# Attention by query halves: two key tiles of values per block, maxima read 1024 wide

### What is the reference?

```python
ct_q = x @ Wd_q_w + Wd_q_b
query = heads(ct_q @ Wu_q_w + Wu_q_b) + heads(_rope(ct_q @ Wq_r_w + Wq_r_b, cos, sin))
ct_kv = x @ Wd_kv_w + Wd_kv_b
key = heads(ct_kv @ Wu_k_w + Wu_k_b) + heads(_rope(x @ Wk_r_w + Wk_r_b, cos, sin))
value = heads(ct_kv @ Wu_v_w + Wu_v_b)
attn = jnp.einsum('bhqd,bhkd->bhqk', query, key) / scale
attn = jax.nn.softmax(attn, axis=-1)
out = jnp.einsum('bhqk,bhkd->bhqd', attn, value)
x = x + (out.transpose(0, 2, 1, 3).reshape(b, s, d_model) @ Wo_w + Wo_b) + ffn(xn)
```

### What does the change do?

A group goes through two halves of 512 queries. In each half four pairs of key tiles follow; a pair has 8 score tiles (2 key tiles, 4 heads), and then one block of 8 values matmuls of 512 queries for the pair before, all into one PSUM bank. The side stream has two pairs of banks, 4 and 5, 6 and 7: a maximum is two matmuls of 512 keys and one VectorE read of 1024, which writes the negated maximum at once. One side item comes after every second score tile. Turning and projecting a finished half also takes two banks at a time; the first half of the last row is finished inside the last group.

```diff
-SLOTS = 3
-MAXES = 2 * G4 * QT
-AHEAD = 14
-SIDE = (3, 7, 6)
+PAIRS_KT = 2
+PAIRS_G = 2 * KT // PAIRS_KT
+PTILES = PAIRS_KT * G4
+SLOTS = PAIRS_G * PTILES // 2
+MAXES = G4 * QT
+AHEAD = 7
+PVB = 3
+SIDE = (4, 6)
...
 def side_stream(g, first, last):
+    seq = [] if last and g == NG - 1 else [("max", n, 1) for n in range(AHEAD, MAXES)] + [("neg",)]
+    if not (last and g >= NG - 2):
+        seq = seq[:-1] + [("max", 0, 2), ("max", 1, 2)] + seq[-1:] + [("max", n, 2) for n in range(2, AHEAD)]
+    extra = {}
+    if not (first and g == 0):
+        extra[6] = ("norm", 1)
+    extra[22] = ("norm", 0)
+    if g == 0 and not first:
+        extra |= {2: ("turn", 0), 8: ("out", 0), 12: ("turn", 1), 17: ("out", 1)}
+    if last and g == NG - 1:
+        extra |= {25: ("turn", 0), 29: ("out", 0)}
+    out = []
+    pace = max(1.0, len(seq) / SLOTS)
+    at = 0
+    for slot in range(SLOTS):
+        upto = min(len(seq), int(pace * (slot + 1) + 1e-6))
+        out.append(([extra[slot]] if slot in extra else []) + seq[at:upto])
+        at = upto
...
+            def max_into(which, n, bank):
+                return nc.vector.tensor_reduce(nmax[:, which, n], PS[:, bank:bank + 2, :].rearrange("p b k -> p (b k)"),
+                                               AX.X, ALU.max, negate=True)
...
-            def values(g, n, kt, quarter, first):
...
-                for j in range(G4):
-                    ins = mm(PS[LO * j:LO * j + VW, 4 + half, q0:q0 + 256], Vg[:, g % 2, kt, j, :], expP[:, kt % 2, j, quarter * 256:(quarter + 1) * 256],
-                             start=kt == 0 and q0 == 0, stop=kt == KT - 1, skip_group_check=True)
...
+            def values(g, n, p, first):
+
+                pe.wait_ge(s["exp_done"], n * TILES + (p + 1) * PTILES)
+                if p == 0:
+                    pe.wait_ge(s["vg_done"], n + 1)
+                if p % 4 == 0 and not (first and p == 0):
+                    pe.wait_ge(s["pv_done"], 2 * n + p // 4)
+                for i in range(PTILES):
+                    kt, j = p % 4 * PAIRS_KT + i // G4, i % G4
+                    ins = mm(PS[LO * j:LO * j + VW, PVB, :], Vg[:, g % 2, kt, j, :], expP[:, p % 2 * PAIRS_KT + i // G4, j, :],
+                             start=kt == 0, stop=kt == KT - 1)
+                ins.then_inc(s["pv_ready"], 1)
...
+                    for p in range(PAIRS_G):
+                        for i in range(PTILES):
+                            tile = p * PTILES + i
...
+                            elif not (first and g == 0 and tile < 3):
+                                pe.wait_ge(s["exp_done"], number - 2)
+                            mm(PS[:, score_bank(g, tile), :], qkb[g][0:AUG, 1, j, kt * P:(kt + 1) * P],
+                               qkb[g][0:AUG, 0, j, half * 512:(half + 1) * 512], start=True, stop=True).then_inc(s["sc_ready"], 1)
+                            if i % 2 == 0:
+                                continue
+                            for u in stream[tile // 2]:
+                                number = side_base(b) + k
...
+                                source = {"neg": ("max", MAXES - 1, 1), "turn": ("norm", u[-1]), "out": ("turn", u[-1])}.get(u[0])
+                                side_use(u, number, side_bank(first, k), g, n, number if flat[at] == source else number - 1)
...
+                        if p > 0:
+                            values(g, n, p - 1, first and g == 0)
```

More of the change, by code:

```diff
@@ L48 @@
 KT = S // P
-HALVES = 2 * G4 * KT
+TILES = 2 * G4 * KT
 QT = S // P
@@ L142, in uses @@
 def uses(first, last):
-    return [sum(len(p) for st in side_stream(g, first, last) for p in st) for g in range(NG)]
+    return [sum(len(p) for p in side_stream(g, first, last)) for g in range(NG)]
 def program(nc, x, wdq, wdkv, wuq, wqr, wkr, wuk, wuv, wo, cols, buv, bo, gate, fc1, b1, fc2, b2, const,
@@ L271, in program @@
         OT = view(KB * S).rearrange("p (k t) -> p k t", k=KB)
[L272 removed]
+        pvs = view(S).rearrange("p (h q) -> p h q", h=2)
         qkb = [qkbuf[:, n, :, :, :] for n in range(2)]
@@ L296, in program, with score_bank @@
         PER_EXPERT = MAXES // E
-        def score_bank(g, st, half):
-            return SCORES[(g * HALVES + st * 2 + half) % 3]
+        def score_bank(g, tile):
+            return SCORES[(g * TILES + tile) % 3]
         lead_uses = [("max", 0, 2), ("max", 1, 2), ("neg",)] + [("max", n, 2) for n in range(2, AHEAD)]
@@ L309, in side_base, with at_use @@
             return b * U_MID + (LEAD + U_FIRST - U_MID)
-        assert U_MID % 3 == 0
+        assert U_MID % 2 == 0
         def side_bank(first, k):
-            return SIDE[(k if first else U_FIRST + k) % 3]
-        def lead_bank(k):
-            return 6 + k % 2
+            return SIDE[(k if first else U_FIRST + k) % 2]
         def flat_stream(g, first, last):
-            return [u for st in side_stream(g, first, last) for p in st for u in p]
+            return [u for p in side_stream(g, first, last) for u in p]
         def before_group(g, first, last):
             return sum(uses(first, last)[:g])
-        def at_neg(g, first, last):
-            return before_group(g, first, last) + flat_stream(g, first, last).index(("neg",)) + 1
+        def at_use(u, g, first, last):
+            return before_group(g, first, last) + flat_stream(g, first, last).index(u) + 1
         TAIL = side_base(B - 1) + sum(uses(False, True))
-        tail_uses = [("norm", 0), ("norm", 1)] + [("turn", n) for n in range(4)] + [("out", n) for n in range(4)]
-        tail_needs = {2: 1, 4: 2, 6: 4, 8: 6}
+        tail_uses = [("norm", 1), ("turn", 1), ("out", 1)]
         @block.sync
@@ L345, in _ @@
             sp.sem_inc(s["stored"], 2)
+            sp.sem_inc(s["out_out"], 16)
             first = 3 * P + LO + 1
@@ L453, in _, with load_base @@
             load_aug(0, MAXES + 3)
+            def load_base(b):
+                sp.dma_start(accb, acc[bass.ds(b * S, S), :].rearrange("(t p) d -> p t d", p=P)).then_inc(s["accb_in"], 16)
             def attend_row(b, first, last):
@@ L457, in attend_row @@
                     if g == 0 and not first:
-                        sp.dma_start(accb, acc[bass.ds((b - 1) * S, S), :].rearrange("(t p) d -> p t d", p=P)).then_inc(s["accb_in"], 16)
-                    if g == 2 and not first:
-                        sp.wait_ge(s["side_done"], side_base(b) + before_group(2, first, last))
+                        load_base(b - 1)
+                    if g == 1 and not first:
+                        sp.wait_ge(s["side_done"], side_base(b) + at_use(("out", 1), 0, first, last))
                         sp.dma_start(out[bass.ds((b - 1) * S, S), :].rearrange("(t p) d -> p t d", p=P), outs).then_inc(s["out_out"], 16)
+                    if g == 2 and last:
+                        load_base(b)
                     if not (last and g == NG - 1):
-                        load_aug((g + 1) % NG, side_base(b) + at_neg(g, first, last))
-                    if g == 3 and not first:
-                        sp.wait_ge(s["out_out"], b * 16)
+                        load_aug((g + 1) % NG, side_base(b) + at_use(("neg",), g, first, last))
                     if not last:
-                        sp.wait_ge(s["sc_ready"], (b * NG + g + 1) * HALVES)
+                        sp.wait_ge(s["sc_ready"], (b * NG + g + 1) * TILES)
                         load_qk(b + 1, g)
@@ L719, in _, with outputs @@
                     expert(h, cc)
[L722 to L729, removed]
+            def outputs(number, half):
+                act.wait_ge(s["pv_ready"], (number + 1) * (PAIRS_G // 2))
+                nc.scalar.activation(pvs[:, half, :], PS[:, PVB, :], ACT.Copy).then_inc(s["pv_done"], 1)
             def attend_row(b, first, last):
@@ L733, in attend_row @@
                     n = b * NG + g
[L734 to L743, removed]
-                                                 ACT.Exp, scale=SCALE).then_inc(s["exp_done"], 1)
-                        if not (first and g == 0) and st in (2, 4):
-                            outputs(n, st // 2 - 1)
+                    for p in range(PAIRS_G):
+                        if not (first and g == 0 and p < 2):
+                            act.wait_ge(s["pv_ready"], n * PAIRS_G + p - 1)
+                        for i in range(PTILES):
+                            tile = p * PTILES + i
+                            act.wait_ge(s["sc_ready"], n * TILES + tile + 1)
+                            nc.scalar.activation(expP[:, p % 2 * PAIRS_KT + i // G4, i % G4, :], PS[:, score_bank(g, tile), :],
+                                                 ACT.Exp, scale=SCALE).then_inc(s["exp_done"], 1)
+                            if p % 4 == 1 and i == 1 and not (first and g == 0 and p == 1):
+                                if first and g == 0:
+                                    for c in range(2):
+                                        act.wait_ge(s[f"o_out{c}"], 64 * E // 2)
```

(126 more changed lines are left out.)

66 lines of the change are left out of this document (12 added, 54 removed).

### Where does the old version spend its time?

One profiled execution on the slowest core, in us unless ns is written; L12 is line 12 of the kernel. 1 busy time (PEld: TensorE's weight loads), 2 busy tenths in 40 slices (PEclk: granted clock), 3 DMA queues, 4 the chain that ended last, 5 costly groups with the idle time before them and its releaser, 6 DMA issues.

```text
span 1365.0 us, 23706 instructions
## 1 busy us (share of the span) xinstructions
PE 1266.5 (93%) x8022; PEld 526.7 (39%) x8022; DVE 978.1 (72%) x1778; ACT 692.0 (51%) x1221; POOL 284.5 (21%) x211
## 2 busy tenths in 40 slices
PE   4776876899999999999999999999999999999998
PEld 2333433566566665233233242332342332343324
DVE  8699998332222227888988979887879889878822
ACT  3513131131111113777676657676656776666795
POOL 6546465553444421000000100000100000100010
PEclk8999888799999998999999999998999999999999
DMA  8621314366553311022024022113020221300010
GB/s 279 195 50 46 92 46 88 118 198 166 151 143 96 97 28 17 2 47 48 5 45 74 14 41 56 26 48 67 16 48 12 68 49 19 61 2 2 32 33 32
DMA packets 78068, 90.57 MB, mean 66 GB/s; under 512 B 14344, under 2 KB 62472, under 8 KB 77832
## 3 DMA queue, kind: packets, MB, share of 16 engines
q1 hardware_dynamic: 71816, 80.63, 23.3%
q0 software_dynamic: 6144, 8.52, 3.2%
HBM read 59.11 MB, written 29.49 MB: 65 GB/s over the span
## 4 chain that ended last, share of the span: by engine, by line
PE 73%; DVE 10%; issue 7%; POOL 5%; DMA 2%; ACT 1%; DVEq 0%; SPq 0%; POOLq 0%; ACTq 0%
PE PS L1305 20%; PE PS L1212 19%; PE PS L1330 16%; PE PS L1278 8%; POOL acc L613 3%; PE PS L1229 2%; PE PS L1261 2%; DVE cand L822 2%; DVE qkbuf L863 1%; DVE qkbuf L860 1%; DMA arena<-table,idx 1%; PE PS L1220 1%; POOL arena L573 1%; PE PS L1189 1%; DVE stat L772 1%
## 5 line engine op out<-in xcount | busy, mean ns | idle before, releaser
L743 ACT ACTIVATE expP<-PS 128x512 f32<-128x512 f32 x1024 | 555.4, 595 | 264.3 <-PE PS L1330 264.0
L972 DVE TENSOR_REDUCE marks<-PS 128x1 f32<-128x512 f32 x960 | 627.0, 688 | 76.2 <-PE PS L1212 74.9
L1305 PE MATMUL PS<-expP,Vg 128*17 128x256 f32 x4096 | 321.3, 386 | 0.1
L1212 PE MATMUL PS<-arena 96*128 96x512 bf16 x512 | 190.7, 384 | 0.0
L1212 PE MATMUL PS<-qkbuf 96*128 96x512 bf16 x448 | 170.6, 390 | 4.4 <-issue 2.7
L1330 PE MATMUL PS<-qkbuf 99*128 99x512 bf16 x512 | 155.5, 385 | 0.0
L1330 PE MATMUL PS<-arena 99*128 99x512 bf16 x512 | 153.4, 380 | 0.0
L1305 PEld LDWEIGHTS PS<-expP,Vg 128*17 128x17 f32 x4096 | 68.2, 95 | 210.5 <-issue 204.0
L711 ACT ACTIVATE arena<-PS,arena 128x512 f32<-128x512 f32 x64 | 43.9, 687 | 194.4 <-PE PS L1261 194.4
L1278 PE MATMUL PS<-expP,arena 128*128 128x256 f32 x512 | 121.0, 395 | 0.0
L1261 PE MATMUL PS<-arena,expP 128*128 128x512 f32 x256 | 119.2, 592 | 1.9 <-DVE arena L1006 1.7
(11 more groups left out here) (134 smaller groups left out, 1073.7 us busy)
## 6 DMA issues: line engine op xcount, KB each, us to landing
expP<-fc SPq DMA_DIRECT2D x16, 1024.0 KB, 7.9
qk<-arena SPq DMA_DIRECT2D x96, 128.0 KB, 2.3
qkbuf<-qk SPq DMA_DIRECT2D x112, 64.0 KB
arena<-qk SPq DMA_DIRECT2D x112, 64.0 KB
qkbuf<-x SPq DMA_DIRECT2D x8, 512.0 KB, 4.4
acc<-arena SPq DMA_DIRECT2D x8, 512.0 KB, 3.9
table<-arena SPq DMA_DIRECT2D x8, 512.0 KB, 4.1
arena<-acc SPq DMA_DIRECT2D x4, 1024.0 KB, 11.8
```

Of the source, the lines that this page charges most:

```text
L743: nc.scalar.activation(expP[:, kt % 2, j, half * 512:(half + 1) * 512], PS[:, score_bank(g, st, half), :], ACT.Exp, scale=SCALE).then_inc( ...
L972: nc.vector.tensor_reduce(hmax[:, which, u[1]:u[1] + 1], PS[:, bank, :], AX.X, ALU.max).then_inc(s["side_done"], 1)
L1212: ins = mm(PS[:, bank, :], q[:, j, qt * P:(qt + 1) * P], k[:, j, half * 512:(half + 1) * 512], start=True, stop=True)
L1305: ins = mm(PS[LO * j:LO * j + VW, 4 + half, q0:q0 + 256], Vg[:, g % 2, kt, j, :], expP[:, kt % 2, j, quarter * 256:(quarter + 1) * 256], s ...
```

### How long did it take before?

| what | value |
|---|---|
| median of 3 executions | 1364.63 us (1363.05 to 1368.62) |
| profiled execution (span) | 1365.0 us |
| TensorE busy in 600 to 750 us | 150.00 of 150, granted clock 1.00 |
| VectorE, ScalarE busy there | 133.27, 106.27 us |
| values matmul of 256 columns, float32 (L1305), x4096 | mean 386 ns |
| expert matmul of 512 columns, float32 (L1261), x256 | mean 592 ns |
| exponential of 128x512 (L743), x1024 | mean 595 ns |

### What was predicted before the run?

It took the chain through VectorE's return between blocks as the bound: 6.0 us a pair against 6.12, some 13 us over 8 pairs and 16 groups; tail gain and last-group loss, about 5 us each, cancel: 1352 us, range 1322 to 1388.

### Did it help?

New time over old: 1.0057, so slower.

Over 20 executions of each kernel the changed one takes 1375.68 us and the one before 1368.0: a ratio of 1.0057, 95% interval 1.0044 to 1.0071. The change makes the kernel slower by about 0.6%. The profiled execution spans 1372.2 us, 7.2 more than that of before.

The account below looks back on a forecast made before the run.

Parts of the forecast that it names:

- A regular pair takes 6.0 us instead of 6.12: Attention, four old steps as one pair: two reads queued before a block hold TensorE, leaving 0.1 of 0.8 us saved.
- the sum: Forecast total: some 13 us saved over 8 pairs and 16 groups, tail and last group about cancelling, giving 1352 us.
- Normalisations and the negation cost what they cost before: Extra items in attention's side stream: the central forecast of 1352 us added nothing for them.
- the way to the other side: Strongest counter-case: three extra items per group cost 0.7 us each more, giving 1385 us; slower by over 0.5% had 0.28.
- The last group loses about 5 us and the shorter tail gives about 5 back: End of attention: three score banks don't cover a 1.9 us block; half the final rows done earlier returns some 5 us.
- VectorE's maxima fall from 8 x 0.69 to 4 x 1.22 us: VectorE's reads of maxima per pair: wider reads bring its own work to 4.9 us, a limit not reached.

### Why was the prediction wrong?

The prediction was 1352 us and a faster kernel; it is 0.57% slower (0.44 to 0.71), at 1375.68 us.

**The main cause of the outcome.** TensorE's own work fell as meant, and nearly all of it went into waits behind the longer values block. In the kernel before, TensorE has no gaps and a group takes 50.0 us. With VectorE reading half of each maximum's scores, ScalarE half of each score tile, and all matmuls kept, a group of the changed kernel takes 44.6 us: the change takes 5.4 us of work off TensorE. The changed kernel takes 49.5. So 4.9 of the 5.4 us come back as waits. At most two maxima can lie ready for VectorE, 2 x 1.155 us of reads; from the end of the second read of a pair to the next maximum that VectorE can read it takes 3.56 us, 1.85 of them the values block. So VectorE idles 1.25 us in each regular pair (8 score tiles, 4 maxima and one values block, with nothing else between), and TensorE can't start the next block until VectorE has read two maxima in series. Cutting each block in two, with nothing else changed, brought the kernel from a ratio of 1.0057 to 0.9923: with blocks of 0.99 us a regular pair has hardly any wait left, and the change is a gain.

The 0.5 us a group that were left, some 7.5 us over 15 groups, turned into a small loss by two things: the last group, which has no maxima, with the end behind it (+7.5 us), and TensorE's wait in row 1 for output rows that were loaded and biased too late (about 6.6 us in the profiled execution). Of the rest of the 7.2 us by which the profiled execution is longer, -3.1 fall ahead of attention and, by difference, some 4 to the ends of rows; neither was followed.

**Which return it is.** TensorE can go on when an engine has read a PSUM bank and so returned it. VectorE's reads halved: a regular pair falls from 5.87 to between 5.63 and 5.69 us. ScalarE's halved: 5.87, no change. Both: 5.41. So VectorE ends last and ScalarE stands about 0.2 us behind; the profile's own account, which gives ScalarE the longer waits (11.2 us against 3.1 in 50 us), names the one met first: with ScalarE's reads halved the wait for VectorE rose from 3.1 to 8.9 us.

**Step by step.**

- *A regular pair takes 6.0 us instead of 6.12, as VectorE's two reads stand in series between two blocks.* Right in kind; the saving was put too low: 5.87, so it is 0.25 us and not 0.12. By the timeline VectorE starts 1.08 us after the block's end (said 1.06), the fourth maximum starts 2.41 us later (said 2.45 for the reads and 0.15 for the return), 0.53 us to the block (said 0.43) and 1.85 for it (said 1.9). 8 pairs at 0.25 us are 2.0 us a group, 30 over 15 groups, where the sum had 13 in all.
- *Normalisations and the negation cost what they cost before.* The sum put this at nothing, and it is the first step that failed. By the lengths of pairs the extra items of a group cost 50.0 - 8 x 6.12 = 1.0 us before and 49.5 - 8 x 5.87 = 2.5 after. A pair with a normalisation is now 0.87 us longer than a regular one, where before the two normalisations of a group added 0.26 and 0.43. With both engines' reads halved the extras cost 44.6 - 8 x 5.41 = 1.3 us: about half of the 2.5 is waiting, too. I had this as the way to the other side, at 0.7 us more for each of three items; it came at 1.5 us more a group altogether, about 23 us over 15 groups, and ate three quarters of the pairs' gain. Of the 13 us forecast some 7.5 are left; that it is not less is luck, as the pairs gained more than the sum said.
- *The last group loses about 5 us and the shorter tail gives about 5 back.* The last group, without maxima, went from 36.0 to 44.8 us. Its regular pair rose from 4.37 to 5.26, 0.89 us in each, by the mechanism that I had, three score banks against a 1.85 us block: with ScalarE's reads halved it fell to 4.23 and the group to 37.7. On top, the half that is now finished inside the group is turned and projected there, 1.0 and 3.6 us of TensorE's time. The tail, from the last exponential's end on, gave back 1.3 us, from 16.7 to 15.4, and not 5. The chain at the end has about half of the turning and projecting left (1.1 and 3.7 us, before 2.1 and 7.2), but 0.7 us more of values blocks behind the last exponential, and what VectorE does now stands in it: 0.7 us of normalising, a copy of 1.2 us, and a last add of 1.2 us instead of 0.7. Together +7.5 where the sum had 0: as much as the 7.2 us by which the profiled execution is longer.
- *Not foreseen: the bias that GpSimd adds.* The rows to which the projection is added are loaded and biased just ahead of it; before, 46 us lay between their starts (bias at 752.9, first add at 799.3 us). In the profiled execution one row of three waited, 5 us of TensorE standing and 6.8 us, in part the same, at a granted clock of 0.50: a pair of 16.68 us instead of about 10.1. Moving the projections to the next group took the wait away and brought the ratio from 1.0057 to 1.0030, about half of the loss, though the intervals touch, so the share is not sure.
- *VectorE's maxima fall from 8 x 0.69 to 4 x 1.22 us.* The durations are right, but reads in line overlap: 0.60 us from start to start at 512 elements (in the kernel before, five reads took 3.09 us together), 1.155 at 1024. The wide read is worth 0.05 us, not 0.16. With two reads of 512 in its place a pair rose by only 0.13 us. The 4.9 us that I took for VectorE's own limit were really 4.6.

On that last point the Trainium skill's page "Vector Engine (DVE) Microarchitecture Reference", section 5.2 (measured stream behaviour on trn2), has a rate of 1.0417 ns per column and about 75 ns per instruction once the queue overlaps. An estimate from it is 0.61 us for 512 elements and 1.14 for 1024. The trace agrees within 2%, with 0.60 and 1.155 for reads out of PSUM.

Open: the 4.83 us of the last group's pair with cut blocks, where 4.4 was expected, was not followed further, nor its 4.23 us with ScalarE's reads halved, where 3.7 was expected, nor the part of the extras that isn't waiting. Cut blocks and moved projections were not tried together.

### What carries over to other kernels?

A longer block on the busiest engine saves switches (here 0.7 us per four blocks), but the engines behind it must have enough lying ready. Count what lies ready in microseconds (pieces that fit into the banks, times the time of one read) and set it beside the whole way to the next piece, not the block alone, before counting the saving: here 2.31 us for VectorE against 3.56, of which the return is 0.10, the fourth maximum 0.53, the block 1.85, and two scores with a new maximum 1.08. Where a change is meant to relieve an engine without gaps, look for the chain that will close next, here block, first maximum, two reads, fourth maximum, block, and price the rare items in that chain as well, since each of them now meets a wait. To find which of two engines holds a third, shorten each alone and both together: the waits in a profile name the one that was met first, and shortening that one alone may give nothing.

### What did the runs show of the hardware?

- VectorE's reads of PSUM in line start 0.60 us apart though each lasts 0.68 to 0.69 (512 elements), and 1.155 us apart at a duration of 1.217 (1024): the duration is not the cost.
- Four float32 matmuls on four groups of 32 partitions, 512 columns each, cost 0.99 us up to the next matmul, and eight of them 1.84 to 1.85; before, four of 256 columns cost 0.56. Together with the 0.1 us that the matmul ahead of a block takes longer (0.53 for two instead of 0.43), a switch costs about 0.2 us.
- When TensorE stood for 5.07 us (744.56 to 749.63), its granted clock was 0.50, or 1.2 GHz, from 748.2 to 755.0 us, and two wide matmuls took 0.86 us (751.31 to 752.17 in the timeline) instead of 0.43; this wait was paid again in the matmuls after it.
